# A graph kernel rebuilt: inputs laid out ahead of it, scores from products and row sums, masks added by VectorE

## What was changed

The whole kernel is rewritten around the same computation and the same pipeline of graphs.

- The host lays x, x transposed, adj, adj transposed, the weights and the bias columns out ahead of the launch, in the tiling that the kernel wants. adj transposed is a second 1 MB load for each graph.
- TensorE no longer transposes weights, x or x1. It transposes h once, in float32, where it transposed the high and the low half, and the halves of the transpose are made from the bank, high by ScalarE, low by VectorE.
- The scores come from y1: GpSimd multiplies it with the two centred score vectors (128x1024), VectorE sums the products and scales them; four transposes of broadcast columns spread s1 over the partitions. The product x1 times the first vector, its split and the four score matmuls with their mask matmuls are gone.
- GpSimd makes the mask (off) as 0 or -BIG; VectorE adds it to the scores in the instruction that takes the minimum; ScalarE's Prelu takes the place of its Relu.
- The first layer norm is applied by ScalarE (four activations) where VectorE did it.
- Gate tiles are overwritten in their banks; gate n has two banks.
- All steps are written out (no hardware loop), and one order per engine serves first, middle and last steps; unused parts drop out.

The core of the diff:

```diff
-            def to_nat(t, k):
...
-                for part, src_T in ((0, hT_hi), (1, hT_lo)):
-                    for s in range(NT):
-                        last = nc.tensor.transpose(p_turn[:, part * N + s * P:part * N + (s + 1) * P],
-                                                   src_T[:, k + 1, s * P:(s + 1) * P], ident_r[:, :])
...
-            def score(b, j):
...
-                nc.tensor.matmul(dst, two_rows_r[:, :], g.s1_parts[:, :], start=True, stop=False)
-                for s in range(NT):
-                    last = nc.tensor.matmul(dst[:, s * P:(s + 1) * P],
-                                            off[:, b % RING, s, j * P:(j + 1) * P], mask_eye[:, :],
-                                            start=False, stop=(s == NT - 1))
...
+@block.sync
+    for t in range(B + LAG + 2):
+        b = t - LAG
+        if has(t + 1):
+            load_x(t + 1)
+            load_adj(t + 1)
+        if has(t + 2):
+            load_xT(t + 2)
+        if has(b + 1):
+            load_x_res(b + 1)
+            load_adjT(b + 1)
+        if has(b - 1):
+            store(b - 1)
...
+@block.gpsimd
+    def root(b, which):
+        g = attention(b)
+        pool.wait_ge(var_made[which], b + 1)
+        nc.gpsimd.tensor_tensor(g.var_eps[:, which, :], g.mv[:, which, :, 1], eps[:, :], ALU.add)\
+            .then_inc(eps_added[which], 1)
+        nc.gpsimd.tensor_tensor(g.minus_mean[:, which, :], g.mv[:, which, :, 0], minus_one[:, :], ALU.mult)\
+            .then_inc(mean_negated[which], 1)
+        pool.wait_ge(eps_added[which], b + 1)
+        nc.gpsimd.tensor_tensor(g.rstd[:, which, :], g.var_eps[:, which, :], minus_half[:, :], ALU.pow)\
+            .then_inc(rstd_made[which], 1)
+        pool.wait_ge(mean_negated[which], b + 1)
+        pool.wait_ge(rstd_made[which], b + 1)
+        nc.gpsimd.tensor_tensor(g.shift[:, which, :], g.minus_mean[:, which, :], g.rstd[:, which, :],
+                                ALU.mult).then_inc(shift_made[which], 1)
+    def products(b):
+        g = attention(b)
+        pool.wait_ge(y1_made, b + 1)
+        if b == 0:
+            pool.wait_ge(wa_mid_made, 2)
+        nc.gpsimd.tensor_tensor(
+            g.prod[:, :, :, :],
+            g.y1[:, :, :].rearrange("p (o s) d -> p o s d", o=1).broadcast_to([P, 2, NT, D]),
+            wa_mid[:, :, :].rearrange("p w (o d) -> p w o d", o=1).broadcast_to([P, 2, NT, D]),
+            ALU.mult).then_inc(prod_made, 1)
+    def make_off(b):
+        g = attention(b)
+        pool.wait_ge(adjT_loaded, 16 * (b + 1))
+        if b >= 2:
+            pool.wait_ge(masked, NT * (b - 1))
+        nc.gpsimd.tensor_scalar(g.off[:, :, :], adjT_in[:, :, :], 0.0, -BIG, ALU.is_le, ALU.mult)\
+            .then_inc(off_made, 1)
+    for t in range(B + LAG + 2):
+        b = t - LAG
+        if has(b - 2):
+            root(b - 2, 1)
+        if has(b):
+            products(b)
+            root(b, 0)
+        if has(b + 1):
+            make_off(b + 1)
...
+@block.tensor
+    def turn_h(g, k):
+        pe.wait_ge(h_made, PLACE[g, k] + 1)
+        if k == 0 and has(g + 1 - LAG):
+            pe.wait_ge(y1_made, g + 1 - LAG + 1)
+        elif SPLITS[g, k] >= 1:
+            pe.wait_ge(nat_hi_made, SPLITS[g, k])
+            pe.wait_ge(nat_lo_made, SPLITS[g, k])
+        turn(p_nat, hT[g % RING][(k + 1) % 2]).then_inc(nat_turned, 1)
+    def spread_s1(b):
+        g = attention(b)
+        pe.wait_ge(s12_made, b + 1)
+        if b >= 1:
+            pe.wait_ge(yT_kept, b)
+        for s in range(NT):
+            last = nc.tensor.transpose(p_gat[:, s * P:(s + 1) * P],
+                                       g.s12[:, 0, s:s + 1].broadcast_to([P, P]), ident[:, :])
+        last.then_inc(s1_spread, 1)
+    for t in range(B + LAG + 2):
+        b = t - LAG
+        if has(t - 1):
+            message_z(t - 1, 0)
+        if has(b - 1):
+            times_w(b - 1)
+        if has(t - 2):
+            hidden_n(t - 2, 2)
+        if has(b):
+            turn_h3(b)
+        if has(t - 2):
+            aggregate(t - 2, 2)
+            hidden_r(t - 2, 2)
+            hidden_z(t - 2, 2)
+        if t == 1:
+            pe.wait_ge(wc_lo_made, 2)
+        if has(t - 1):
+            turn_h(t - 1, 0)
+        if has(t - 2):
+            message_r(t - 2, 2)
+            message_z(t - 2, 2)
+            message_n(t - 2, 2)
+        if has(b):
+            spread_s1(b)
+        if has(t - 1):
+            aggregate(t - 1, 1)
+            hidden_z(t - 1, 1)
+            hidden_r(t - 1, 1)
+            hidden_n(t - 1, 1)
+            message_r(t - 1, 1)
+            message_z(t - 1, 1)
+            if t == 1:
+                pe.wait_ge(wc_lo_made, 3)
+            message_n(t - 1, 1)
+        if has(t):
+            aggregate(t, 0)
+            hidden_r(t, 0)
+            hidden_n(t, 0)
+            hidden_z(t, 0)
+            if t == 0:
+                pe.wait_ge(wc_lo_made, 1)
+                fold_a(p_gat)
+            message_r(t, 0)
+            message_n(t, 0)
+        if has(t - 1):
+            turn_h(t - 1, 1)
+        if has(b):
+            attend(b)
...
+@block.scalar
+    def high_nat(g, k):
+        act.wait_ge(nat_turned, SPLITS[g, k] + 1)
+        nc.scalar.activation(nat_hi[g % RING][:, :], p_nat[:, :], ACT.Identity).then_inc(nat_hi_made, 1)
+    def normalize_x1(b):
+        g = attention(b)
+        act.wait_ge(y1_made, b + 1)
+        normalize(b, 0, g.x1, g.y1).then_inc(x1_made, 1)
+    def leaky(b, j):
+        g = attention(b)
+        act.wait_ge(masked, NT * b + j + 1)
+        act.wait_ge(s12_made, b + 1)
+        nc.scalar.activation(g.prob[:, j, :], g.prob[:, j, :], ACT.Prelu, bias=g.s12[:, 1, j:j + 1],
+                             alpha=1.0 / ALPHA).then_inc(leaky_done, 1)
+    def exp_tile(b, j):
+        g = attention(b)
+        act.wait_ge(neg_max_made, b + 1)
+        act.wait_ge(leaky_done, NT * b + j + 1)
+        nc.scalar.activation(g.prob[:, j, :], g.prob[:, j, :], ACT.Exp, bias=g.neg_max[:, j:j + 1], scale=-ALPHA,
+                             accum_out=g.col_sum[:, j:j + 1]).then_inc(exp_done, 1)
...
+@block.vector
+    def low_nat(g, k):
+        dve.wait_ge(nat_hi_made, SPLITS[g, k] + 1)
+        nc.vector.tensor_tensor(nat_lo[g % RING][:, :], p_nat[:, :], nat_hi[g % RING][:, :].bitcast(f32),
+                                ALU.subtract).then_inc(nat_lo_made, 1)
+    def sum_dots(b):
+        g = attention(b)
+        dve.wait_ge(prod_made, b + 1)
+        nc.vector.tensor_reduce(g.dots[:, :, :], g.prod[:, :, :, :], AX.X, ALU.add).then_inc(dots_made, 1)
+    def scale_dots(b):
+        g = attention(b)
+        dve.wait_ge(dots_made, b + 1)
+        dve.wait_ge(rstd_made[0], b + 1)
+        nc.vector.tensor_tensor(
+            g.s12[:, :, :], g.dots[:, :, :],
+            g.rstd[:, 0, :].rearrange("p (o s) -> p o s", o=1).broadcast_to([P, 2, NT]), ALU.mult)\
+            .then_inc(s12_made, 1)
+    def mask_tile(b, j):
+        g = attention(b)
+        dve.wait_ge(s1_spread, b + 1)
+        dve.wait_ge(off_made, b + 1)
+        nc.vector.tensor_tensor_reduce(g.prob[:, j, :], p_gat[:, :], g.off[:, j, :], -1.0, 3e38,
+                                       ALU.add, ALU.min, g.least[:, j:j + 1]).then_inc(masked, 1)
+    def negate_max(b):
+        g = attention(b)
+        dve.wait_ge(masked, NT * b + NT)
+        nc.vector.tensor_tensor(g.v_min[:, :], g.least[:, :], g.s12[:, 1, :], ALU.add).then_inc(v_min_made, 1)
+        dve.wait_ge(v_min_made, b + 1)
+        nc.vector.scalar_tensor_tensor(g.neg_max[:, :], g.v_min[:, :], ALPHA, g.v_min[:, :], ALU.mult,
+                                       ALU.min).then_inc(neg_max_made, 1)
+    for t in range(B + LAG + 2):
+        b = t - LAG
+        if has(t - 1):
+            make_e(t - 1, 0)
+        if has(b):
+            add_x(b)
+        if has(t - 1):
+            make_h(t - 1, 0)
+        if has(b):
+            node_stats(b, 0)
+            moments(b, 0)
+        if has(t - 2):
+            agg_part(t - 2, 2)
+        if has(b):
+            sum_dots(b)
+        if has(t - 1):
+            low_h(t - 1, 0)
+            low_nat(t - 1, 0)
+        if has(b):
+            scale_dots(b)
+        if has(t - 2):
+            make_t1(t - 2, 2)
+            make_t2(t - 2, 2)
+        if has(t + 1):
+            low_xT(t + 1)
+        if has(b):
+            mask_tile(b, 0)
+            mask_tile(b, 1)
+            mask_tile(b, 2)
+        if has(t - 1):
+            agg_part(t - 1, 1)
+        if has(b):
+            mask_tile(b, 3)
+        if has(t - 2):
+            make_d(t - 2, 2)
+        if has(b):
+            negate_max(b)
+        if has(t - 2):
+            make_e(t - 2, 2)
+        if has(t - 1):
+            make_t1(t - 1, 1)
+            make_t2(t - 1, 1)
+        if has(b - 1):
+            add_elu(b - 1)
+        if has(t - 2):
+            make_h(t - 2, 2)
+        if has(t - 1):
+            make_d(t - 1, 1)
+        if has(t):
+            agg_part(t, 0)
```

(172 more changed lines are left out.)

1470 lines of the change are left out of this document (328 added, 1142 removed).

## What the kernel has to compute

```python
A = (adj != 0).astype(x.dtype)
h = x
for i in range(3):
    m = jnp.einsum('bnd,de->bne', h, weight[i])
    aggr = jnp.einsum('bst,bsd->btd', A, m)
    h = _gru_cell(aggr, h, w_ih, w_hh, b_ih, b_hh)   # r, z, n gates
x = _layernorm(x + h)
...
h = x @ W
s1, s2 = h @ a[:128, 0], h @ a[128:, 0]
e = jax.nn.leaky_relu(s1[:, :, None] + s2[:, None, :], negative_slope=0.2)
att = jnp.where(adj > 0, e, -9e15)
att = jax.nn.softmax(att, axis=1)
h_prime = jnp.einsum('bij,bjo->bio', att, h)
x = _layernorm(x + jax.nn.elu(h_prime))
```

## Where the time went without the edit

| | |
|---|---|
| time, three runs | 510.79, 509.75, 510.61 us |
| span of the profiled execution | 509.1 us |
| TensorE matmul busy | 472.5 us (93%), 2357 instructions |
| TensorE weight loads busy | 355.1 us (70%) |
| VectorE busy | 432.8 us (85%), 1169 instructions |
| ScalarE busy | 389.7 us (77%), 711 instructions |
| GpSimd busy | 69.9 us (14%), 108 instructions |
| HBM traffic | 25.56 MB read, 4.19 MB written, 58 GB/s over the span |
| chain that ended last | TensorE 86%, VectorE 5%, ScalarE 4%, DMA 2% |

### One profiled run, no edit

How to read it: one execution, slowest core, us unless ns; L and a number is a source line. 1 busy time by engine, 2 the same in 40 slices (tenths; PEclk the granted TensorE clock), 3 DMA queues, 4 the chain that set the end, 5 groups by cost and what they waited for, 6 DMA issues and landing times.

```text
span 509.1 us, 8612 instructions
## 1 busy us (share of the span) xinstructions
PE 472.5 (93%) x2357; PEld 355.1 (70%) x2357; DVE 432.8 (85%) x1169; ACT 389.7 (77%) x711; POOL 69.9 (14%) x108
## 2 busy tenths in 40 slices
PE   6699799999999999999999999999999999987681
PEld 4477687777778687777778787877777787745341
DVE  4577688989999998989999998989899999687744
ACT  3555478688788889798888889798888888776473
POOL 1000100003020210303020210303030200202012
PEclk9899899999999999999999999999999999999786
DMA  5230203030303113030403012030403010100001
GB/s 175 82 104 26 100 0 125 1 125 21 125 1 96 48 31 113 21 124 21 124 0 122 22 44 100 21 124 21 124 11 123 10 41 0 43 0 15 8 5 57
DMA packets 34639, 29.94 MB, mean 59 GB/s; under 512 B 1080, under 2 KB 26432, under 8 KB 34624
## 3 DMA queue, kind: packets, MB, share of 16 engines
q1 hardware_dynamic: 33680, 29.30, 17.9%
q10 hardware_dynamic: 944, 0.46, 0.3%
HBM read 25.56 MB, written 4.19 MB: 58 GB/s over the span
## 4 chain that ended last, share of the span: by engine, by line
PE 86%; DVE 5%; ACT 4%; DMA 2%; issue 2%; POOL 0%; SPq 0%; POOLq 0%; DVEq 0%
PE p_agg L436 17%; PE p_gat L573 10%; PE p_r L412 4%; PE p_z L412 4%; PE p_z L414 4%; PE p_z L413 4%; PE p_r L414 4%; PE p_r L413 4%; PE p_in L584 3%; PE p_turn L502 3%; PE p_hn L412 2%; PE p_in L412 2%; PE p_in L414 2%; PE p_in L413 2%; PE p_hn L413 2%; PE p_hn L414 2%
## 5 line engine op out<-in xcount | busy, mean ns | idle before, releaser
L436 PE MATMUL p_agg<-edge,h_nat 128*128 (+1 forms) x384 | 99.8, 402 | 0.0
L436 PEld LDWEIGHTS p_agg<-edge,h_nat 128*128 128x128 f32 x384 | 70.5, 190 | 15.2 <-ACT h_nat L877 0.4
L368 POOL TENSOR_TENSOR var_eps<-mv,eps 128x4 f32<-128x4 f32 x30 | 10.6, 353 | 423.2 <-DVE mv L1317 423.2
L573 PE MATMUL p_gat<-prob,x_div 128*128 128x512 f32 x120 | 55.0, 602 | 2.3 <-DVE x_div L1366 2.3
L838 ACT ACTIVATE agg_hi<-p_agg 128x512 fp32r<-128x512 f32 x48 | 28.8, 599 | 27.6 <-PE p_agg L436 26.5
L1222 DVE TENSOR_TENSOR agg_lo<-p_agg,agg_hi 128x512 fp32r<-128x512 f32 x48 | 33.2, 691 | 16.9 <-ACT agg_hi L838 15.9
L932 ACT ACTIVATE prob<-neg_e,neg_max 128x512 f32<-128x512 f32 x60 | 43.0, 720 | 0.8 <-DVE neg_max L1353 0.8
L868 ACT ACTIVATE nn<-t,cols 128x512 f32<-128x512 f32 x48 | 34.6, 722 | 11.5 <-DVE t L1239 11.2
L573 PEld LDWEIGHTS p_gat<-prob,x_div 128*128 128x128 f32 x120 | 22.9, 193 | 26.1 <-issue 22.1
L877 ACT ACTIVATE h_nat<-p_turn 128x1024 fp32r<-128x1024 f32 x32 | 32.9, 1027 | 10.0 <-PE p_turn L502 9.5
L852 ACT ACTIVATE tr<-p_r,half_b 128x512 f32<-128x512 f32 x48 | 33.0, 687 | 8.2 <-PE p_r L414 8.0
(11 more groups left out here) (201 smaller groups left out, 1233.0 us busy)
## 6 DMA issues: line engine op xcount, KB each, us to landing
adj_in<-in_adj SPq DMA_DIRECT2D x16, 1024.0 KB, 6.9
x_nat<-in_x SPq DMA_DIRECT2D x16, 256.0 KB, 2.7
x_res<-in_x SPq DMA_DIRECT2D x15, 256.0 KB, 7.2
out<-out_nat SPq DMA_DIRECT2D x15, 256.0 KB, 2.3
out<-hT SPq DMA_DIRECT2D x1, 256.0 KB, 2.6
w_nat<-in_L_gnn_weight ACTq DMA_DIRECT2D x1, 192.0 KB
whh_nat<-in_L_gnn_w_hh SPq DMA_DIRECT2D x1, 192.0 KB, 4.2
wih_nat<-in_L_gnn_w_ih ACTq DMA_DIRECT2D x1, 192.0 KB
```

The costliest lines, as they stand in the source:

```text
L436: last = nc.tensor.matmul(p_agg[:, :], h_nat[:, k, part, s * D:(s + 1) * D], edge[:, b % RING, s, :], start=(s == 0 and part == 1), stop=( ...
L573: last = nc.tensor.matmul(g.gat[:, :], g.x1_div[:, j, :], g.prob[:, j, :], start=(j == 0), stop=(j == NT - 1))
```

## Expected

The prediction took TensorE to bound the old kernel's middle, and VectorE with its waits to set the new step of about 27 us. Its sum was 510.6 - 20 (steps) - 10 (end) - 2 = 479 us, range 457 to 504.

## Measured

The kernel now needs 13.7% more time.

The rewritten kernel took 580.59 us in the median of four runs (577.41 to 581.62) against 510.7 us for the kernel before on the same chip: the ratio is 1.137, with a 95% interval of 1.133 to 1.140. The forecast of 479 us, 457 to 504, is missed by 102 us, and on the wrong side. The profiled execution has a span of 579.8 us (before 509.1 us).

The account below looks back on a forecast made before the run.

Parts of the forecast that it names:

- TensorE sheds about 4 us a graph, and VectorE falls to about 25 us, so that a step takes about 27 us: Regular steps: TensorE falls to 24.5 us, VectorE from 26.6 to about 25, the step from 28.5 to about 27.
- GpSimd's wide work puts new links between the engines, but a step is still set by VectorE: Regular steps: despite new links from GpSimd's products and root chain, VectorE and its waits set about 27 us.
- The other side: Regular steps: slow GpSimd work delays VectorE and scores; step 29.5 us, time about 520 us; chance of slower 0.11.
- Start-up changes little: Before graph 0's attention, at 56.6 us in the old kernel: little change, since less is turned but more is loaded.
- The end loses some 10 us: Last graphs, a chain of latencies: losing the x1 transpose and split and the s1 split saves some 10 us.
- The rival that contention of GpSimd and VectorE explains the loss: From the follow-up runs: GpSimd's mask stretches VectorE instructions; with loads first, time stays above 555 us; no chance given.
- the 20 forecast: Regular steps: thirteen full steps save 1.5 us each, 20 us.
- 2 more: Last term of the forecast's sum, 2 us taken off without being tied to a part of the kernel.

## Looking back

### Why the prediction was wrong

The main cause: the rewritten kernel makes the attention mask with one GpSimd instruction of 7.2 us (VectorE does it in 1.2 us), and that instruction starts at the end of a step, because its load stands in the load queue behind a load that waits for the state of layer 2. GpSimd works its list in order, so the small work behind the mask (the root of the output norm, four small instructions that make its scale; then the products for the scores) is late, ScalarE and VectorE stop in front of it, and the next state of layer 2 is late: a ring, a chain of waits that closes on itself, of 34.2 us for each graph, where TensorE had set a step of 28.5 us. With only the order of the loads changed, so that the mask's input comes first, the kernel took 503.3 us instead of 580.6; with only the mask moved to VectorE, 503.8 us; with both, 502.5 us. The kernel before took 509.5 us beside these. The load is one way to put the mask there, not the only one: with the loads early, but the root of the output norm placed ahead of the mask in GpSimd's order, the kernel took 578.6 us, and the same order with the loads as they were (585.8 us) had a ring of 33.2 us without a load.

Point by point:

- *TensorE sheds about 4 us a graph, and VectorE falls to about 25 us, so that a step takes about 27 us.* Right in kind, a little too large for TensorE. Once the ring was open by the order of the loads, steps took 26.4 us with TensorE and VectorE both 97% busy (77.40 and 77.22 of 80 us): 25.6 us of TensorE a step, where it had been 28.4 (59.88 of 60 us), so 2.8 us shed and not 4, and 25.5 us of VectorE. Twelve steps took 322.8 us against 350.9 before.
- *GpSimd's wide work puts new links between the engines, but a step is still set by VectorE.* This is the step that failed. I had no row for a wide GpSimd instruction (the longest kind in the kernel before took 1.15 us in the mean, on four elements) and gave the mask no time of its own, and I did not follow the load queue. Its order was in the diff: x, adj, then x transposed with a wait for the state of layer 2, then the mask's load. From there 7.7 us of load and 7.2 us of mask reach into the next step, and the output norm is ahead of the layers in ScalarE's list. With the one load that waits put last, and nothing else, the kernel took 527.7 us.
- *The other side: GpSimd's wide work is slow and holds up VectorE, so that scores come late: a step of 29.5 us, 520 us in all.* Right that it is slow and holds others up; path and size were not. VectorE waited for GpSimd's products for 4.3 us in all. ScalarE waited 70.2 us for the output norm's scale, and VectorE behind it 58.3 us for the high half of the aggregate. The steps took 33.1 us in the mean, because a load in front of the mask and two queues behind it close a ring, where I had added a delay.
- *Start-up changes little.* Wrong by 16 us: the first attention began at 72.6 us instead of 56.6. Of this, 4.3 us are one low half of x that met the mask (4.99 instead of 0.68 us). In the six edited kernels, none of which has that meeting before its first attention, it began at 66.1 to 67.8 us. The 10 us or so that all of them lose were not isolated by a run; in the rewritten kernel TensorE was busy for 12.64 of the 20 us from 20 to 40, where it had been for 17.49, in an order of instructions that also serves the middle.
- *The end loses some 10 us.* Wrong. From the last attention's start to the end it did lose 5.3 us, but from graph 12 to graph 15 it grew by 13.7: the old end had an order of its own in which the last two attentions began 10.5 us apart (462.37 and 472.91); in the one order for all steps they are 25.9 us apart.

So the ring is not the whole miss. With the order of the loads mended the kernel still took 24 us more than the 479 forecast: in its trace the twelve steps gained 28 us, more than the 20 forecast, but the start lost 10.5 and the stretch from graph 12 to the end 7.0, where the sum took off 10 (and 2 more, for which it names no reason).

The clock is a consequence that adds to the ring. From 160 to 220 us the granted clock was 0.89, and from 340 to 460 us 0.86, where the kernel before had 1.00 in both. In the ring, at 173 us, TensorE stood idle for 5.84 us in front of the nine matmuls on the aggregate; these then took 0.43 us each (the first 0.76) at a granted clock of 0.50, the lower level of 1.2 GHz, where they take 0.23 us with the loads first, at 1.00 and with idle times below 1 us in such a step. By these durations that is, as an estimate, some 2 us of the ring's 34.2.

The rival that contention of GpSimd and VectorE explains the loss is out. The stretched VectorE instructions of the rewritten kernel (two that make the 0-or-1 adjacency, "edge", of 7.27 and 7.98 us where one takes 1.2; two low halves of 4.99 and 4.98 instead of 0.68; four small additions of up to 1.86 instead of 0.16) add up to 26.4 us, and only three of them, 17 us, come while the ring holds. They do not set its period: of the intervals between the loads of the mask's input, the two with a stretched instruction are 32.3 and 34.4 us long, the others 33.7 to 34.2; the third, the edge of 7.98 us, comes after the last of these loads and can have cost 6.8 us at most. And the time does not follow the stretching: the kernel with only the root moved ahead of the mask had 4.3 us of it and took 585.8 us, the one with the load of x transposed put last had 38 us and took 527.7. The Trainium skill, page "SBUF — State Buffer", section "SBUF: two separate sides", describes such stretching: GpSimd and VectorE share a port pair, and of two instructions that need it the later one waits. This trace agrees as to who waits: the edge, with one input, and additions and subtractions with two inputs in SBUF were held where they met a mask, and none with an input in PSUM was seen stretched.

### What to carry to other kernels

A small instruction moved to an idle engine inherits what stands in front of it there. Before moving wide work to GpSimd, measure the instruction by itself (the mask took 7.2 us there and 1.2 on VectorE), and follow its input back through the load queue to the wait that lets it go: if that wait is late in a step and something behind the instruction is needed early in the next, the step has become a ring, and no engine's busy time shows it. A load that waits for a late result belongs last in its queue: putting it there was worth 53 us of 581, and putting the mask's loads ahead of all others as well, 77. Check the order of the engine too: a long instruction behind small work that is ready only at the end of a step closes a ring without any load (578.6 us with the loads early).

### What the runs showed of the hardware that was not expected

GpSimd's cost does not follow from the size alone: the products, two inputs and 1,024 elements in float32, took 2.37 us, 2.3 ns an element; the mask, one input and 2,048 elements from int32 to bf16 with two operations, took 7.09 us at the least, 3.5 ns an element. The Trainium skill, page "GPSIMD Engine Reference", section "Engine selection", gives instructions of one input about line rate and those of two inputs a factor of 2 to VectorE. For the mask the measured factor is 5.8 (7.09 to 1.22 us), and the measurement decides; which part of it lies in the types and which in the second operation was not tried.

How long VectorE is held depends on what it holds. The edge (one input) that began 0.9 us after a mask ended 1.1 us after it: here are both, from the timelines of the rewritten kernel.

```profile
360.78 7.09 POOL L302 TENSOR_SCALAR off<-adjT_in 128x2048 bf16<-128x2048 int32 x1 [18.49 <-DMA adjT_in<-in_adjT]
```

```profile
361.68 7.27 DVE L710 TENSOR_SCALAR edge<-adj_in 128x2048 fp32r<-128x2048 int32 x1
```

Instructions with two inputs in SBUF were let go sooner. In the kernel with only x transposed's load put last, an addition of four elements, 0.16 us when alone, began at 248.91 us, took 3.85 us and ended at 252.76, 4.5 us after the mask had begun and 2.6 us before it ended. Ten such additions in that run ended 4.5 us after the start of their mask, wherever they had begun, 0.04 to 3.8 us after it. In the rewritten kernel a low half of x began at 263.27 us and ended at 268.25, 5.3 us after its mask had begun (262.98 us, 7.32 us long) and 2.1 us before its end. The Trainium skill, page "SBUF — State Buffer", section "SBUF: two separate sides", says that the later one waits for the whole instruction; the edge bears this out, and the instructions with two inputs in SBUF do not, as far as GpSimd's spans, which are rough, can tell.
